# A decoder layer: the FFN's bias as a one-row matmul instead of a GpSimd addition, and the weights centred ahead of x in the setup

### Which function is being tuned?

```python
def _layernorm(x, axis=-1, eps=1e-05):
    m = jnp.mean(x, axis=axis, keepdims=True)
    v = jnp.var(x, axis=axis, keepdims=True)
    return (x - m) / jnp.sqrt(v + eps)
...
    def _L0_ffn_ref(x, weights, scale, bias):
        MAX_VAL = 100.0
        w = (weights >= 0.0).astype(x.dtype) * 2.0 - 1.0
        y = jnp.einsum('bsi,oi->bso', x, w)
        y = y * scale + bias
        y = jnp.clip(y, -MAX_VAL, MAX_VAL)
        return y
    x = x + _L0_attn_ref(_layernorm(x, axis=-1), L0_attn_W_qkv, L0_attn_W_out)
    x = x + _L0_xattn_ref(_layernorm(x, axis=-1), ctx_1024, ctx_1024, L0_xattn_Wq, L0_xattn_bq, L0_xattn_Wk, L0_xattn_bk, L0_xattn_Wv, L0_xattn_bv, L0_xattn_Wo, L0_xattn_bo)
    x = x + _L0_ffn_ref(_layernorm(x, axis=-1), L0_ffn_weights, L0_ffn_scale, L0_ffn_bias)
    return x
```

### What does the change do?

The bias of the FFN is held as one row instead of a row broadcast to 128 partitions. A second matmul, a row of 128 ones by that row, accumulates it into the PSUM bank of the FFN's product; GpSimd's addition and its tile go, and clipping reads what ScalarE copied out. In the setup, the identity and the Q weights are loaded ahead of x, and the K weights ahead of the small constants; the rotary tables are turned and the Q and K weights centred ahead of the first x transposes; V, the cross-attention's Q weight and the FFN's weight are centred behind the first half of the K projection. ScalarE and VectorE make the splits in that order too, VectorE those of V behind the rotary products of the first half.

```diff
-        fbias = sb("fbias", [P, D])
+        fbias = sb("fbias", [1, D])
+        ones = sb("ones", [1, P])
...
-        f_biased = two("f_biased", [P, D])
...
-            sp.dma_start(x_in[0][:], x[0:P, :]).then_inc(x_loaded[0], 16)
             sp.dma_start(ident[:], ident_in).then_inc(ident_loaded, 16)
             sp.dma_start(w_raw[0], w_q).then_inc(w_in[0], 16)
+            for par in range(2):
+                sp.dma_start(x_in[par][:], x[par * P:(par + 1) * P, :]).then_inc(x_loaded[par], 16)
             for table in range(2):
                 for twice in range(2):
                     sp.dma_start(rope_raw[:, table, twice, :], rope_in[table][0:SEQ, :]).then_inc(rope_loaded, 16)
-            sp.dma_start(x_in[1][:], x[P:2 * P, :]).then_inc(x_loaded[1], 16)
+            sp.dma_start(w_raw[1], w_k).then_inc(w_in[1], 16)
             for dst, src in small_loads:
                 sp.dma_start(dst, src).then_inc(small_in, 16)
-            sp.dma_start(w_raw[1], w_k).then_inc(w_in[1], 16)
...
# TensorE, tile b (tile a likewise)
-                    mm(ffn_psum_b[:, 0:D], x2nT[b6.par][:], fw[:], start=True, stop=True).then_inc(t_ffn, 1)
+                    mm(ffn_psum_b[:, 0:D], x2nT[b6.par][:], fw[:], start=True, stop=False)
+                    mm(ffn_psum_b[:, 0:D], ones[:], fbias[0:1, :], start=False, stop=True).then_inc(t_ffn, 1)
...
# TensorE, behind the first half of K
                     projection_t(k0_psum, 1, 0).then_inc(t_k0, 2)
+                    if not b1.exists(2):
+                        pe.wait_ge(rope_ready, 1)
+                        centred(2)
+                        pe.wait_ge(fw_ready, 1)
+                        pe.wait_ge(v_split, 1)
+                        mm(REST[:, 0:D], centre[:], cwq_raw[:], start=True, stop=True)
+                        mm(REST[:, D:2 * D], centre[:], fw_raw[:], start=True, stop=True).then_inc(rest_centred, 1)
...
# TensorE, ahead of all steps (it stood behind the transpose of the first x tile)
+            pe.wait_ge(rope_loaded, 4 * 16)
+            for table in range(2):
+                last = transpose(SPLIT_SLOT[2][:, table * SEQ:(table + 1) * SEQ],
+                                 rope_raw[:, table, :, :].rearrange("p a d -> p (a d)"), ident[0:SEQ, 0:SEQ])
+            last.then_inc(rope_turned, 1)
+            pe.wait_ge(centre_ready, 1)
+            for of in SPLIT_ORDER[0:2]:
+                centred(of)
             run(pe, step, 6)
...
# VectorE, behind k_cos of the first pair
                     times(k_cos[0], k0_psum, rope_c).then_inc(d_k0, 2)
+                    if not b2.exists(2):
+                        dve.wait_ge(w_high, 3)
+                        tt(w_lo[2][:], SPLIT_SLOT[2][:], w_hi[2][:].bitcast(F32), ALU.subtract).then_inc(v_split, 1)
+                        dve.wait_ge(rest_centred, 1)
+                        nc.vector.tensor_copy(cwq[:], REST[:, 0:D])
+                        nc.vector.tensor_copy(fw[:], REST[:, D:2 * D]).then_inc(rest_split, 1)
...
# GpSimd, tile b (tile a likewise)
                     pool.wait_ge(a_f, b6.n + 1)
-                    tt(f_biased[b6.par][:], f_raw[b6.par][:], fbias[:], ALU.add).then_inc(g_fb, 1)
-                if b6.exists():
-                    pool.wait_ge(g_fb, b6.n + 1)
                     pool.sem_inc(g_to_clip)
-                    ts(f_clipped[b6.par][:], f_biased[b6.par][:], CLIP, -CLIP, ALU.min, ALU.max).then_inc(g_clipped, 1)
+                    ts(f_clipped[b6.par][:], f_raw[b6.par][:], CLIP, -CLIP, ALU.min, ALU.max).then_inc(g_clipped, 1)
```

More of the change, by code:

```diff
@@ L151, in decoder_layer @@
         SWAPS = 4 * 16
-        act_setup, pool_setup, centre_ready, w_centred, w_high, w_split = map(
-            sem, ["act_setup", "pool_setup", "centre_ready", "w_centred", "w_high", "w_split"])
+        act_setup, pool_setup, centre_ready, w_centred, w_high, w_split, v_split = map(
+            sem, ["act_setup", "pool_setup", "centre_ready", "w_centred", "w_high", "w_split", "v_split"])
         fw_doubled, fw_ready, rest_centred, rest_split, rope_turned, rope_ready = map(
@@ L179, in decoder_layer @@
         g_q0, g_q1, g_k0, g_k1 = map(sem, ["g_q0", "g_q1", "g_k0", "g_k1"])
-        g_xlo, g_fb, g_x1bo, g_probs, g_cprobs, g_clipped, g_y = map(
-            sem, ["g_xlo", "g_fb", "g_x1bo", "g_probs", "g_cprobs", "g_clipped", "g_y"])
+        g_xlo, g_x1bo, g_probs, g_cprobs, g_clipped, g_y = map(
+            sem, ["g_xlo", "g_x1bo", "g_probs", "g_cprobs", "g_clipped", "g_y"])
         t_to_s, t_to_o, t_to_co = map(sem, ["t_to_s", "t_to_o", "t_to_co"])
@@ L253, in decoder_layer @@
         REST = slot[1][:, BANK:2 * BANK]
-        FIRST_IN = [(w_split, 1), (w_split, 3), (w_split, 2), (ident_loaded, 16), (ident_loaded, 16)]
+        FIRST_IN = [(w_split, 1), (rest_split, 1), (w_split, 2), (ident_loaded, 16), (ident_loaded, 16)]
         def read_out(held, me, s):
@@ L271, in decoder_layer @@
             (wo[:], w_o), (cwk[:], c_wk), (cwv[:], c_wv), (cwo[:], c_wo), (cbq[:], c_bq), (cbv[:], c_bv),
-            (cbo[:], c_bo.broadcast_to([P, D])), (fbias[:], f_bias.broadcast_to([P, D])),
+            (cbo[:], c_bo.broadcast_to([P, D])), (fbias[:], f_bias),
         ]
@@ L484, in step @@
                         pe.wait_ge(rest_split, 1)
+                    if not b6.exists(2):
+                        pe.wait_ge(rest_in, ALL_REST)
+                    if not b6.exists(2):
+                        pe.wait_ge(pool_setup, 2)
                     if not b6.looped:
                         pe.wait_ge(a_x2T, b6.n + 1)
-                    mm(ffn_psum_b[:, 0:D], x2nT[b6.par][:], fw[:], start=True, stop=True).then_inc(t_ffn, 1)
+                    mm(ffn_psum_b[:, 0:D], x2nT[b6.par][:], fw[:], start=True, stop=False)
+                    mm(ffn_psum_b[:, 0:D], ones[:], fbias[0:1, :], start=False, stop=True).then_inc(t_ffn, 1)
                 if b4.exists():
@@ L506, in step @@
                     if not a2.exists(2):
-                        pe.wait_ge(w_split, 3)
+                        pe.wait_ge(v_split, 1)
                     projection(v_psum_a, a2).then_inc(t_v, 1)
@@ L605, in step @@
                         pe.wait_ge(rest_split, 1)
+                    if not a5.exists(2):
+                        pe.wait_ge(rest_in, ALL_REST)
+                    if not a5.exists(2):
+                        pe.wait_ge(pool_setup, 2)
                     if not a5.looped:
                         pe.wait_ge(a_x2T, a5.n + 1)
-                    mm(ffn_psum_a[:, 0:D], x2nT[a5.par][:], fw[:], start=True, stop=True).then_inc(t_ffn, 1)
+                    mm(ffn_psum_a[:, 0:D], x2nT[a5.par][:], fw[:], start=True, stop=False)
+                    mm(ffn_psum_a[:, 0:D], ones[:], fbias[0:1, :], start=False, stop=True).then_inc(t_ffn, 1)
                 if b1.exists():
@@ L651, in step @@
                     transpose(x_psum_a[:, 0:P], xn[0][a0.par][:], ident[:]).then_inc(t_xT, 1)
[L652 to L668, removed]
                 if b3.exists():
@@ L706, in step, with centred @@
                     transposes(probs_t_psum_a, probs[a2.par]).then_inc(t_pT, 1)
+            def centred(of):
+                pe.wait_ge(w_in[of], 16)
+                for to, cols in zip(halves(SPLIT_SLOT[of]), halves(w_raw[of])):
+                    last = mm(to, centre[:], cols, start=True, stop=True)
+                last.then_inc(w_centred, 1)
+            pe.wait_ge(rope_loaded, 4 * 16)
[6 more added lines that the diff above has]
+                centred(of)
             run(pe, step, 6)
@@ L730, in step @@
                     nc.scalar.activation(xn[0][b1.par][:], x_in[b1.par][:], ACT.Identity, scale=rstd_x[:, b1.par:b1.par + 1]).then_inc(a_xn[0], 1)
+                    if not b1.exists(2):
+                        for i, of in enumerate(SPLIT_ORDER[0:2]):
+                            act.wait_ge(w_centred, i + 1)
+                            copy(w_hi[of][:], SPLIT_SLOT[of][:]).then_inc(w_high, 1)
                 if b5.exists():
@@ L757, in step @@
                     copy(xnT_hi[:, own(a1)], x_psum_a[:, 0:P]).then_inc(a_xT, 1)
[L758 to L761, removed]
                 if b5.exists():
@@ L918, in step @@
                     nc.vector.bn_aggr(mv_x[:, a1.par, :], stats[0][a1.par][:]).then_inc(d_mv[0], 1)
-                    if not a1.exists(2):
-                        dve.wait_ge(ident_loaded, 16)
-                        ts(centre[:], ident[:], 1.0, 1.0 / D, ALU.mult, ALU.subtract).then_inc(centre_ready, 1)
                 if b1.exists():
@@ L930, in step @@
                         nc.vector.tensor_copy(rope_s[:], SPLIT_SLOT[2][:, SEQ:2 * SEQ]).then_inc(rope_ready, 1)
+                        for i, of in enumerate(SPLIT_ORDER[0:2]):
+                            dve.wait_ge(w_high, i + 1)
+                            tt(w_lo[of][:], SPLIT_SLOT[of][:], w_hi[of][:].bitcast(F32), ALU.subtract).then_inc(w_split, 1)
                         dve.wait_ge(small_in, ALL_SMALL)
@@ L935, in step @@
```

(13 more changed lines are left out.)

### Where does the old version spend its time?

How to read it: one execution, slowest core, us unless ns; L and a number is a source line. 1 busy time by engine, 2 the same in 40 slices (tenths; PEclk the granted TensorE clock), 3 DMA queues, 4 the chain that set the end, 5 groups by cost and what they waited for, 6 DMA issues and landing times.

```text
span 958.2 us, 44881 instructions
## 1 busy us (share of the span) xinstructions
PE 912.8 (95%) x18386; PEld 812.6 (85%) x18386; DVE 845.3 (88%) x1291; ACT 646.4 (67%) x1350; POOL 808.1 (84%) x1032
## 2 busy tenths in 40 slices
PE   4699999999999999999999999999999999999885
PEld 2588888988998899889889998998899899889763
DVE  2779999999999999999999999999999999999752
ACT  2146776777677677767767776677777767767763
POOL 1567888989988998999898999988999999898845
PEclk9899999999999999999999999999999999999997
DMA  4544444433444433334443333444433344443100
GB/s 127 129 104 107 118 118 97 110 94 88 105 119 116 115 95 93 90 94 120 117 119 96 94 95 88 115 118 118 106 95 95 88 104 120 115 112 96 44 12 15
DMA packets 81810, 95.83 MB, mean 100 GB/s; under 512 B 14560, under 2 KB 64864, under 8 KB 81760
## 3 DMA queue, kind: packets, MB, share of 16 engines
q1 hardware_dynamic: 81760, 95.12, 40.9%
HBM read 15.37 MB, written 4.19 MB: 20 GB/s over the span
## 4 chain that ended last, share of the span: by engine, by line
PE 91%; ACT 2%; DVE 1%; SPq 1%; POOL 1%; DMA 1%; issue 1%; POOLq 0%; DVEq 0%; ACTq 0%
PE bank L450 12%; PE slot L475 11%; PE slot L443 7%; PE slot L458 6%; PE slot L405 6%; PE slot L407 6%; PE slot L406 6%; PE slot L434 6%; PE slot L468 5%; PE slot L413 3%; PE slot L414 3%; PE slot L415 3%; PE slot L422 2%; PE bank L573 1%; PE bank L501 1%; PE bank L608 1%
## 5 line engine op out<-in xcount | busy, mean ns | idle before, releaser
L405 PE MATMUL slot<-xnT_split,w_hi 128*128 128x256 f32 x512 | 156.6, 306 | 9.7 <-POOL xnT_split L1150 4.5
L407 PE MATMUL slot<-xnT_split,w_lo 128*128 128x256 f32 x512 | 145.8, 285 | 0.0
L406 PE MATMUL slot<-xnT_split,w_hi 128*128 128x256 f32 x512 | 145.6, 284 | 0.0
L450 PE MATMUL bank<-wo,oT 128*128 128x128 f32 x1024 | 124.7, 275 | 2.4 <-ACT oT L861 1.6
L450 PEld LDWEIGHTS bank<-wo,oT 128*128 128x128 f32 x1024 | 121.9, 192 | 5.6 <-issue 2.9
L405 PEld LDWEIGHTS slot<-xnT_split,w_hi 128*128 128x128 f32 x512 | 98.4, 192 | 11.5 <-ACT v L798 3.7
L406 PEld LDWEIGHTS slot<-xnT_split,w_hi 128*128 128x128 f32 x512 | 99.1, 193 | 0.1
L407 PEld LDWEIGHTS slot<-xnT_split,w_lo 128*128 128x128 f32 x512 | 97.8, 191 | 0.0
L443 PEld LDWEIGHTS slot<-pT,v 64*64 64x64 f32 x4096 | 66.9, 134 | 26.3 <-issue 26.3
L877 DVE TENSOR_TENSOR q_cos<-slot,rope_c 128x1024 f32<-128x1024 f32 x64 | 77.4, 1210 | 2.1 <-PE slot L407 1.5
L877 DVE TENSOR_TENSOR k_cos<-slot,rope_c 128x1024 f32<-128x1024 f32 x64 | 77.5, 1211 | 1.7 <-issue 1.7
(11 more groups left out here) (168 smaller groups left out, 2857.3 us busy)
## 6 DMA issues: line engine op xcount, KB each, us to landing
q_swap<-q_sin SPq DMA_DIRECT2D x256, 128.0 KB, 2.3
k_swap<-k_sin SPq DMA_DIRECT2D x256, 128.0 KB, 2.3
xv<-xnT_split SPq DMA_DIRECT2D x64, 128.0 KB, 2.3
x_in<-in_x SPq DMA_DIRECT2D x64, 64.0 KB, 1.8
x_res<-in_x SPq DMA_DIRECT2D x64, 64.0 KB, 1.8
ctxT<-in_ctx_t SPq DMA_DIRECT2D x64, 64.0 KB, 1.9
out_y<-y SPq DMA_DIRECT2D x64, 64.0 KB, 1.6
probs<-in_w_q SPq DMA_DIRECT2D x1, 512.0 KB, 3.7
```

What stands on the lines that cost most here:

```text
L405: mm(cols, hi, xnT_hi, start=True, stop=False)
L406: mm(cols, hi, xnT_lo, start=False, stop=False)
L407: last = mm(cols, lo, xnT_hi, start=False, stop=True)
L450: last = mm(psum[:, 0:D], oT[t.par][:, pair, :], wo[:, pair, :], start=pair == 0, stop=pair == PAIRS - 1)
```

### How fast was the old version?

| | |
|---|---|
| time, median of 3 runs | 960.38 us (959.58 to 963.26) |
| the profiled execution: its time, its span | 960.01 us, 958.2 us |
| TensorE (PE) busy | 912.8 us, 95% |
| VectorE (DVE) busy | 845.3 us, 88% |
| GpSimd (POOL) busy | 808.1 us, 84% |
| ScalarE (ACT) busy | 646.4 us, 67% |
| mean granted TensorE clock | 0.985 of full |
| chain that ended last, by engine | PE 91%, ACT 2%, DVE 1%, POOL 1% |

### What happened to the run time?

New time over old: 1.0251, so slower.

The changed kernel takes 985.85 us (980.19 to 986.44); the ratio to the kernel before is 1.0251, with an interval of 1.0227 to 1.0274. The runs of the kernel before beside it have a median of 961.82 us. The change makes it slower by about 24 us, outside the range that was predicted.

A forecast was written before the change was run, and what follows sets the result against it. The prediction took TensorE to bound the loop (busy 797.89 of 800 us) and summed 960.4 + 14 (bias matmul) + 1.5 (height change) - 1 (end) - 4 (setup) = 971 us, range 965 to 977.

The forecast's parts named there:

- The direction: Whole kernel: slower, given a chance of 0.82, against 0.12 for the same and 0.06 for faster.
- the reasoning about GpSimd in the loop: Loop, 100 to 900 us: GpSimd, busy 722.09 us, is beside the path, so removing its bias addition buys nothing.
- One term: Loop: a change of tile height, perhaps once in each pair of tiles, costs up to 6 us; 1.5 counted.
- The step that failed: Loop: tile-height change, judged from the FFN's 0.42 us behind 64x64 work; up to 6 us, 1.5 counted.
- The bias matmul itself: Loop, on full TensorE: one row streams as long as 128, so 64 tiles x 0.22 us add about 14 us.
- The GpSimd addition: Loop: taking away GpSimd's bias addition, about 0.45 us a tile, buys nothing.
- The end: Last tiles: three GpSimd additions of 0.43 to 0.47 us go, last FFN grows some 0.4; about 1 us gained.
- The setup: Start: first projection moves from 22.13 to near 17 us; only about 4 us of the 5 reach the loop.
- The wait that it named: Start: V's centring holds the second half of Q until VectorE is through, leaving about 4 of 5 us.
- The rival that the prediction named: Loop: one-row matmul hides behind neighbours; time falls by setup's and end's 5 us to 955.5; faster given 0.06.

### Why was the prediction wrong?

The prediction was 971 us, slower than before; measured were 985.85, slower by 24 us where about 11 were forecast. The direction and the reasoning about GpSimd in the loop held. One term was far too small.

**The main cause.** The loop is bound by TensorE (797.5 of 800 us busy), and the one-row bias matmul adds three changes of height (the number of rows that a matmul sums over) in each pair of tiles: from 128 rows to one in tile a, from one to 128 behind it, and from 128 rows to one in tile b. Each change costs about 0.2 us of the chain: the one-row matmul takes 0.41 us where an equal one on 128 rows takes 0.22, and the full-height projection behind it 0.32 where it takes 0.12. (In tile b the way out costs nothing new, for cross-attention scores on 32 rows follow, and they take 1.02 us with and without the bias ahead of them.) With the same bias put on all 128 rows the kernel took 966.72 us, 1.0068 of the kernel before, against 1.0251 with one row: about 17.6 us come with the height, known to some 3 us. The time of one pair in the loop fell from 28.63 to 28.05 us, which is three times 0.19. With the two FFN matmuls exchanged in tile a, so that the one-row matmul follows 64-row work, one change fewer is made and the pair fell to 28.42 us, the time to 978.33 us (1.018).

That the step costs, and not the one row by itself, stands in the weight loads. An fp32 matmul runs as two passes, each with its load. These are the loads (start us, us) of the FFN's matmul, of the bias matmul and of the projections behind it, first with the bias on one row, then on all 128 rows:

```profile
498.54 0.30 PEld L624 LDWEIGHTS bank<-fw,x2nT 128*128 128x128 f32 x2
498.96 0.29 PEld L625 LDWEIGHTS bank<-fbias,ones 1*128 1x128 f32 x2
499.37 0.19 PEld L405 LDWEIGHTS slot<-xnT_split,w_hi 128*128 128x128 f32 x1
499.48 0.19 PEld L406 LDWEIGHTS slot<-xnT_split,w_hi 128*128 128x128 f32 x1
```

```profile
715.28 0.30 PEld L624 LDWEIGHTS bank<-fw,x2nT 128*128 128x128 f32 x2
715.49 0.30 PEld L625 LDWEIGHTS bank<-fbias,ones 128*128 128x128 f32 x2
715.72 0.19 PEld L405 LDWEIGHTS slot<-xnT_split,w_hi 128*128 128x128 f32 x1
```

Two loads of 0.18 us within 0.29 us start 0.11 us apart. So the second pass over one row follows the first as fast as a pass over 128 rows follows another. Only where the height changes does the next load start late: the first load of the one-row matmul 0.31 us behind the load ahead of it, the first projection's 0.30, where loads of equal height follow each other by about 0.11.

The Trainium skill, "TensorEngine Tiling (Array Packing)", Key Properties, says that changing the tiling mode drains TensorE. The trace agrees that a step between heights costs time, 0.19 to 0.21 us here and in either direction (0.15 in the kernel before, at a transpose behind the 64x64 scores: 0.26 us for 0.11); that the array is empty meanwhile it does not show. The Trainium skill, "TensorE: Matmul & The Clock Gate", LDWEIGHTS, says that a weight load's time goes by columns, not by rows. The trace agrees: the load of one row of ones takes 184 ns, the FFN's load of 128 rows 189 to 192. So a load that is shorter or longer isn't what sets the one-row matmul apart. The loads above start late at a step, but whether the 0.2 us are the emptying of the array or the load that is no longer hidden was not separated here.

**The step that failed.** The prediction saw the change of height as a possible cost, from the 0.42 us that the FFN takes behind the 64x64 matmuls of the self-attention. But it allowed one change in a pair, at most 6 us in all, and put 1.5 into the sum, a quarter of that one change. It measured 17.6. The profile before held the price; what was missing was the count, by going through the neighbours of both new matmuls: what stands ahead of each, what behind it, and which of these steps was there already.

**The bias matmul itself** (14 us expected from 64 times 0.22) cost about 10.4: the kernel with a full-height bias matmul (1.0068) less the one without any bias (0.996) is 0.0108 of 960. The matmuls do take 0.22 us each, 0.44 a pair, but the pair grew by only 0.32 (28.05 for 27.73), since the product of cross-attention's probabilities with V in tile b (L468, mostly 0.89 to 0.93 us of the chain before) mostly took 0.81 or 0.82 once the bias was there, near the 0.79 that it takes in tile a. Why it got its 0.1 us back wasn't tried.

**The GpSimd addition** bought nothing in the loop, as forecast. With the bias left out altogether the pair still took 27.73 us, although GpSimd had 23 us less to do between 100 and 900 us than with its additions in place.

**The end** was expected to gain about 1 us, with one bias matmul of some 0.4 us against three additions of 0.43 to 0.47 us on GpSimd. Instead, in the changed kernel, four one-row matmuls of 0.72 to 0.74 us each are on the chain of the last tiles at a granted clock of 0.59, and from the last cross-attention maximum to the end it is 23.0 us for 20.8 before. With the bias on all 128 rows it is 20.7, so part of the 17.6 us falls here. With no bias at all the kernel took 956.56 us, about 1.5 less than with GpSimd's additions and the same setup, which is within the uncertainty of the two. Each of these stretches at the end is of one execution.

**The setup** was expected to give 4 us. With the new setup alone the kernel took 957.83 us, 0.9976 of the kernel before, about 2.3 us. The prediction put the first projection near 17 us and held that V's centring would eat part of the gain; it came at 15.61 us for 22.13. The wait that it named did come: TensorE stood 2.66 us for VectorE's split of V, and VectorE's product for the second half of Q starts at 27.39 us for 29.04. A second wait, which it did not name, stands beside it. ScalarE stands idle for 7 us until V is centred, with the next pair's normalised x behind it in its order, and the SyncE queue holds the rotary exchange behind the load that waits for this x. The exchange starts at 24.87 us for 27.30, so 2.4 us are left there. This is read from the trace; which of the two waits sets what the loop gains is not shown, as no run changed either.

**Together**, by the ratios: the setup -2.3 us, the addition gone -1.5, the bias matmul at full height 10.4, its height 17.6, in all 24.1 but for rounding. The 14 us forecast for the matmul and the 4 forecast to come back from the setup were both too large, and these two errors partly cancel.

**The rival that the prediction named**, that the one-row matmul hides behind its neighbours, is the contrary of what happened: it cost more than a full-height one.

### What carries over to other kernels?

Price a small matmul on a busy TensorE by its neighbours: list the height of the work ahead of it and behind it, count the steps between heights that are new, and give each the price that the trace shows at the steps already there (0.2 us here). If the engine bounds the loop, a bias row padded to the height of the work around it is far cheaper than one row (about 10 us for 28 here, over the kernel without any bias), and an addition on an engine beside the path is cheaper still (1.5 us here, not clear of noise). All of this was tried on fp32 matmuls of 128 columns alone.

### What was unexpected of the hardware?

A matmul over one row took 0.41 us where the same matmul over 128 rows took 0.22, at the full granted clock and with the same 128 columns. The extra 0.2 us is paid once, on entering: its second pass over one row loads 0.11 us behind the first, as at full height. The full-height projection behind it paid 0.2 us more, and that went away when the full-height FFN matmul stood between the two; by then the one-row matmul had taken over the step from the 64-row work ahead, so that one step fewer was left.
